# Quantised feed-forward kernel: three of eight blocks of the hidden activations are turned by DMA instead of TensorE, and work moves between VectorE, ScalarE and GpSimd

**Profile.** The page is one execution under the profiler, slowest core; times in us unless marked ns, Lnnn a source line. Parts: engine busy times, 40 slices in busy tenths (PEclk is TensorE's granted clock), DMA queues, the critical chain, the costliest instruction groups (busy, mean ns, idle before and its releaser), DMA issues.

```text
span 106.9 us, 2653 instructions
## 1 busy us (share of the span) xinstructions
PE 95.3 (89%) x773; PEld 67.7 (63%) x773; DVE 92.6 (87%) x270; ACT 83.4 (78%) x112; POOL 46.1 (43%) x56
## 2 busy tenths in 40 slices
PE   4975685969799999999999999999999999798990
PEld 1433363646567777777777777776777776566770
DVE  5267879899699998998999999989999999599981
ACT  4026979398898988989797979797979797996710
POOL 6577706542525352625262525352535344435400
PEclk9999999999999999999999999999999999999999
DMA  0997465555713854275328343843314140403025
GB/s 11 305 300 242 161 232 172 156 140 112 227 24 76 269 61 118 52 192 174 101 51 272 88 104 77 234 128 76 94 53 108 39 122 25 135 12 107 0 98 196
DMA packets 21731, 13.75 MB, mean 129 GB/s; under 512 B 11668, under 2 KB 20980, under 8 KB 21724
## 3 DMA queue, kind: packets, MB, share of 16 engines
q1 hardware_dynamic: 21244, 13.05, 43.3%
q0 software_dynamic: 336, 0.62, 1.8%
q10 hardware_dynamic: 144, 0.00, 0.1%
HBM read 7.34 MB, written 4.62 MB: 112 GB/s over the span
## 4 chain that ended last, share of the span: by engine, by line
PE 49%; DMA 12%; DVE 9%; issue 8%; ACT 7%; POOL 7%; SPq 3%; POOLq 1%; ACTq 0%; DVEq 0%
PE h_ps L417 15%; PE gt_ps L442 8%; PE y_ps L406 8%; PE yt_ps L458 7%; PE o_ps L458 7%; POOL mix_rows L334 6%; DMA mix_samples<-in_cond_w,cond_col 5%; DMA mix<-mix_dram 3%; ACT g L798 3%; ACT g_t L807 3%; PE h_ps L458 3%; DVE g_max L593 2%; DMA y_turned<-y_int 2%; DMA mix_dram<-mix_samples 2%; PE h_ps L476 2%
## 5 line engine op out<-in xcount | busy, mean ns | idle before, releaser
L356 POOL TENSOR_SCALAR g_mag<-g,g_inv 128x1024 f32<-128x1024 f32 x31 | 34.7, 1119 | 46.5 <-DVE g_inv L611 46.5
L593 DVE TENSOR_REDUCE g_max<-g 128x1 f32<-128x1024 f32 x32 | 38.8, 1212 | 0.8 <-ACT g L798 0.7
L798 ACT ACTIVATE g<-h_ps,h_scale 128x1024 f32<-128x1024 f32 x32 | 36.0, 1125 | 0.6 <-PE h_ps L417 0.6
L417 PE MATMUL h_ps<-w_t,y_t 128*128 128x512 bf16 x128 | 32.9, 379 | 0.6 <-ACT w_t L826 0.6
L807 ACT ACTIVATE g_t<-gt_ps 128x1024 bf16<-128x1024 f16 x29 | 29.8, 1028 | 2.7 <-PE gt_ps L442 2.4
L406 PE MATMUL y_ps<-x_all,mix 128*128 (+1 forms) x64 | 17.0, 387 | 3.0 <-ACT mix L821 1.1
L442 PE MATMUL gt_ps<-ident,g_mag 128*128 128x128 f16 x240 | 18.3, 219 | 1.2 <-ACT g_t L807 0.6
L442 PEld LDWEIGHTS gt_ps<-ident,g_mag 128*128 128x128 f16 x240 | 15.7, 98 | 4.1 <-POOL g_mag L356 1.8
L417 PEld LDWEIGHTS h_ps<-w_t,y_t 128*128 128x128 bf16 x128 | 11.2, 98 | 8.5 <-ACT w_t L826 0.8
L782 ACT ACTIVATE y_int<-y_ps,y_inv 128x256 int16<-128x256 f32 x26 | 10.9, 470 | 6.0 <-DVE y_inv L575 6.0
L458 PE MATMUL yt_ps<-w_t,g_t 128*128 128x256 bf16 x112 | 14.5, 273 | 0.0
(11 more groups left out here) (79 smaller groups left out, 72.2 us busy)
## 6 DMA issues: line engine op xcount, KB each, us to landing
out<-x_all SPq DMA_DIRECT2D x15, 256.0 KB, 2.2
x_all<-in_x SPq DMA_DIRECT2D x7, 512.0 KB, 3.6
w_in<-in_w SPq DMA_DIRECT2D x2, 512.0 KB, 4.4
w_in<-in_w SPq DMA_DIRECT2D x4, 256.0 KB, 3.3
x_all<-in_x SPq DMA_DIRECT2D x2, 256.0 KB, 4.9
mix_dram<-mix_samples SPq DMA_DIRECT2D x1, 384.0 KB, 2.9
mix<-mix_dram SPq DMA_DIRECT2D x24, 16.0 KB, 1.7
out<-x_all SPq DMA_DIRECT2D x2, 128.0 KB, 1.9
```

The lines of the kernel that those rows point to most:

```text
L356: nc.gpsimd.tensor_scalar(g_mag[:, k, :], g[:, k, :], g_inv[:, k:k + 1], MAGIC, ALU.mult, ALU.add).then_inc(g_mag_ready, 1)
L417: ins = nc.tensor.matmul(h_ps[k % 2][:, n * HALF:(n + 1) * HALF], y_t[:, k // 2, (k % 2) * D + c * P:(k % 2) * D + (c + 1) * P], w1_t[:, c ...
L593: nc.vector.tensor_reduce(g_max[:, k:k + 1], g[:, k, :], AX.X, ALU.max, apply_absolute_value=True).then_inc(g_max_done, 1)
L798: nc.scalar.activation(g[:, k, :], h_ps[k % 2][:, :], ACT.Gelu_apprx_tanh, scale=h_scale[:, k:k + 1]).then_inc(g_ready, 1)
```

**Old kernel.**

- time, median of 3 (lowest to highest): 108.84 us (108.58 to 109.83)
- time of the profiled execution: 108.67 us
- its span: 106.9 us
- TensorE (PE) busy: 95.3 us, 89%
- VectorE (DVE) busy: 92.6 us, 87%
- ScalarE (ACT) busy: 83.4 us, 78%
- GpSimd (POOL) busy: 46.1 us, 43%
- granted TensorE clock: 1.0 of full speed throughout
- chain that ended last: PE 49%, DMA 12%, DVE 9%, issue 8%, ACT 7%, POOL 7%

**Reference program.**

```python
def act_quant(x):
    scale = 127.0 / clip(max(abs(x), axis=-1), EPS)
    return clip(round(x * scale), -128.0, 127.0) / scale

def weight_quant(w):
    scale = 1.0 / clip(mean(abs(w)), EPS)
    return clip(round(w * scale), -1.0, 1.0) / scale

def bitlinear(x, w):
    return einsum('bsd,hd->bsh', act_quant(x), weight_quant(w))

y = einsum('bct,bcd->bdt', x, weights[conditions])
h = gelu(bitlinear(y, w1))               # tanh form
out = x + bitlinear(h, w2)
```

**Patch.**

- Of tiles 2 to 27, TensorE turns five of eight blocks of g. The other three (384 columns) GpSimd writes as bf16 integers (g_q) in a second pass over g_mag, and a DMA transpose puts them into g_t. The copy by ScalarE has 640 columns in place of 1024 for these tiles.
- The cast of a turned pair to bf16 (y_t) moves from VectorE to ScalarE, two steps after that pair's rounding: in a step with k = 0 or 2 ScalarE casts a pair, then does GELU, the copy, and the rounding of the next pair. Before, ScalarE rounded in the steps with k = 1 or 3 and VectorE cast two steps later, between two other operations.
- Four output scales (two of the pair's rows for h, two tiles' for the result) come from one VectorE operation in every second tile, in place of one operation each for the pair and for each tile.
- TensorE mixes ahead of the down product. SyncE issues four more transposes in a quad, and stores of four tiles in place of two. Two more tiles' mixing matrices are gathered directly (DIRECT = 8).

```diff
-    DIRECT = 6
+    DIRECT = 8
     RING = 4
     TURNED = 3
+    HALVED = 2, 28
+    GROUPS = 4
+    SPLIT = 5 * P
...
+        g_q = sb("g_q", [P, RING, H - SPLIT], BF16)
...
+        def y_at(pair, scales, e=0, count=2):
+
+            at = 4 * (pair % GROUPS) + e
+            return scales[:, at:at + count]
+
+        def g_at(tile, scales):
+
+            at = 4 * ((tile // 2 + 2) % GROUPS) + 2 + tile % 2
+            return scales[:, at:at + 1]
...
+        def halved(s):
+
+            return not isinstance(s, int) or HALVED[0] <= s < HALVED[1]
...
+            def turn_half(s, k):
+
+                sp.wait_ge(g_q_ready, s + 1 - HALVED[0])
+                sp.wait_ge(g_q_ready, s + 1 - HALVED[0])
+                sp.sem_inc(turn_issued, 1)
+                sp.dma_start_transpose(g_t[:, k, SPLIT:H].rearrange("p (c q) -> p c q", q=P),
+                                       g_q[:, k, :]).then_inc(g_turned_in[k], 16)
...
-            with sp.Fori(1, QUADS // 2 - 1) as i:
-                for parity in range(2):
-                    quad = 2 * i + parity
-                    turn_pair(2 * quad, 0)
-                    store(2 * quad - 4)
-                    sp.wait_ge(x_in, 16 * quad + 32)
-                    load_x(QUAD * (quad + 2), QUAD).then_inc(x_in, 16)
-                    turn_pair(2 * quad + 1, 1)
-                    store(2 * quad - 3)
-                    sp.wait_ge(y_ready, 2 * quad + 2)
-                    load_mix(quad + 2, parity)
-            for quad in range(QUADS - 2, QUADS):
-                for n in range(2):
-                    turn_pair(2 * quad + n, n)
-                    store(2 * quad - 4 + n)
-            for pair in range(TILES // 2 - 4, TILES // 2 - 1):
-                store(pair)
-            for tile in (TILES - 2, TILES - 1):
-                sp.wait_ge(o_free, tile + 1 + len(o_of))
-                sp.dma_start(out_rows[:, tile:tile + 1, :], x_tiles[:, tile:tile + 1, :]).then_inc(stored, 16)
-            sp.wait_ge(stored, 16 * (TILES // 2 + 1))
+            turn_half(2, 2)
+            turn_half(3, 3)
+
+            for quad in range(1, QUADS - 1):
+                turn_pair(2 * quad + 2, 0)
+                if quad + 3 < QUADS:
+                    sp.wait_ge(x_in, 16 * quad + 48)
+                    load_x(QUAD * (quad + 3), QUAD).then_inc(x_in, 16)
+                turn_half(QUAD * quad, 0)
+                if quad + 2 < QUADS:
+                    load_mix(quad + 2, range(SPT // 2))
+                turn_half(QUAD * quad + 1, 1)
+                turn_pair(2 * quad + 3, 1)
+                if quad >= 2:
+                    store(QUAD * (quad - 2), QUAD)
+                turn_half(QUAD * quad + 2, 2)
+                if quad + 2 < QUADS:
+                    load_mix(quad + 2, range(SPT // 2, SPT))
+                turn_half(QUAD * quad + 3, 3)
...
+            def whole_half(k):
+
+                nc.gpsimd.tensor_scalar(g_q[:, k, :], g_mag[:, k, SPLIT:H], -MAGIC, 1.0,
+                                        ALU.add, ALU.mult).then_inc(g_q_ready, 1)
+
+            for s in range(3):
+                pool.wait_ge(g_inv_ready, s + 1)
+                round_tile(s, s)
+            pool.wait_ge(g_mag_ready, 3)
+            whole_half(2)
+            pool.wait_ge(g_inv_ready, 4)
+            round_tile(3, 3)
+            pool.wait_ge(g_mag_ready, 4)
+            whole_half(3)
+
+            scaled, rounded = pool.alloc_register("scaled"), pool.alloc_register("rounded")
+            pool.reg_mov(scaled, QUAD + 1)
+            pool.reg_mov(rounded, QUAD + 1)
+            with pool.Fori(0, QUADS // 2 - 1):
+                for odd in (1, 0):
+                    for k in range(QUAD):
+                        pool.wait_ge(g_inv_ready, scaled)
+                        pool.reg_add(scaled, scaled, 1)
+                        round_tile(QUAD * odd + k, k)
+                        pool.wait_ge(g_mag_ready, rounded)
+                        pool.reg_add(rounded, rounded, 1)
+                        whole_half(k)
...
-                for c in range(HK):
+                for c in range(SPLIT // P if halved(s) else HK):
...
+                if halved(s):
+                    pe.wait_ge(g_turned_in[k], 16 * quad + 16)
...
-            def step(i, k, stage1_n=None, parity=0):
-                s = QUAD * i + k
-                up(s, k, 2 * i + k // 2)
-                down(s - 4, k)
+            def step(quad, k, stage1_n=None, parity=0):
+                s = QUAD * quad + k
+                up(s, k, quad)
                 if stage1_n is not None:
-                    mix_pair(i + 1, parity, stage1_n)
+                    mix_pair(quad + 1, stage1_n, parity)
+                down(s - 4, k, quad - 1)
...
-                    dve.wait_ge(y_turned_in, 16 * (pair + 1 - TURNED))
-                    nc.vector.tensor_copy(y_t[:, n, :], y_turned[:, n, :]).then_inc(y_t_ready, 1)
...
+            def out_scales(p4, e=0, count=4):
+
+                nc.vector.tensor_tensor(y_at(p4, out_scale, e, count), y_at(p4, unit, e, count),
+                                        w_means[:, e:e + count], ALU.mult).then_inc(scales_ready, 1)
...
             with dve.Fori(0, QUADS // 2 - 1) as i:
-                for quad in (2 * i + 1, 2 * i + 2):
-                    for n in range(2):
-                        stage1_step(quad, 2 * n, 2 * quad + 2 + n, n)
-                        step(quad, 2 * n + 1)
-
-            copy_pair(2 * QUADS - 1, 1)
-            pair_h_scale(1)
+                for odd in (1, 0):
+                    quad = 2 * i + 2 - odd
+                    for k in range(QUAD):
+                        if k % 2 == 0:
+                            pair_scales(2 * quad + 2 + k // 2, 2 * (1 - odd) + k // 2)
+                        finished(quad, k, odd)
+                        tile_scales(QUAD * quad + k, QUAD * odd + k)
+                        if k % 2 == 1:
+                            out_scales(2 * (1 - odd) + k // 2)
...
+            def cast_pair(n, landed):
+
+                act.wait_ge(y_turned_in[n], 16 * landed)
+                nc.scalar.activation(y_t[:, n, :], y_turned[:, n, :], ACT.Copy).then_inc(y_t_ready[n], 16)
...
+                columns = SPLIT if halved(s) else H
+                nc.scalar.activation(g_t[:, k, 0:columns], turned[:, 0:columns], ACT.Copy,
+                                     bias=-HALF_OFFSET).then_inc(g_t_ready, 1)
+
+            def step(quad, odd, k, rounds):
+                s = QUAD * quad + k
+                if k == 0:
+                    cast_pair(1, quad)
+                elif k == 2 and rounds:
+                    cast_pair(0, quad)
+                gelu(s, k, 2 * quad + k // 2, 2 * odd + k // 2)
                 copy_turned(s - 2, (k - 2) % RING)
+                if rounds:
+                    round_pair(2 * (quad + 1) + k // 2, 2 * (1 - odd) + k // 2)
...
+            spread(3, range(SPT))
```

More of the change, by code:

```diff
@@ L172, in adaln_ffn @@
         y_int_ready = sem("y_int_ready")
-        y_turned_in = sem("y_turned_in")
+        y_turned_in = [sem(f"y_turned_in{n}") for n in range(2)]
         turn_issued = sem("turn_issued")
-        y_t_ready = sem("y_t_ready")
+        y_t_ready = [sem(f"y_t_ready{n}") for n in range(2)]
         h_ready = sem("h_ready")
@@ L181, in adaln_ffn @@
         g_t_ready = sem("g_t_ready")
+        g_q_ready = sem("g_q_ready")
+        g_turned_in = [sem(f"g_turned_in{k}") for k in range(RING)]
         y_max_done, y_step_done = sem("y_max_done"), sem("y_step_done")
-        g_max_done, g_step_done, o_scale_done = sem("g_max_done"), sem("g_step_done"), sem("o_scale_done")
+        g_max_done, g_step_done = sem("g_max_done"), sem("g_step_done")
         o_ready = sem("o_ready")
@@ L224, in load_x, with load_mix @@
                 return sp.dma_start(x_tiles[:, bass.ds(first, count), :], x_rows[:, bass.ds(first, count), :])
[L226 to L242, removed]
+            def load_mix(quad, samples):
+                sp.wait_ge(y_ready, 2 * quad - 2)
+                for j in samples:
+                    rows = mix_dram.rearrange("(n j) c d -> j c n d", j=SPT)[j][:, QUAD * quad:QUAD * (quad + 1), :]
+                    diag = mix[quad % 2][C * j:C * j + C, :].rearrange("c (k p) -> c k p", k=QUAD)
+                    sp.dma_start(diag[:, :, C * j:C * j + C], rows).then_inc(mix_in[quad % 2], 16)
             def turn_pair(pair, n):
@@ L249, in turn_pair, with store @@
                 sp.dma_start_transpose(y_turned[:, n, :].rearrange("p (c q) -> p c q", q=P),
[L250 to L255, removed]
+                                       y_int[:, n, :]).then_inc(y_turned_in[n], 16)
+            def turn_half(s, k):
[4 more added lines that the diff above has]
+                                       g_q[:, k, :]).then_inc(g_turned_in[k], 16)
+            def store(first, count):
+                sp.wait_ge(o_free, first + count + len(o_of))
+                sp.dma_start(out_rows[:, bass.ds(first, count), :],
```

(145 more changed lines are left out.)

134 lines of the change are left out of this document (41 added, 93 removed).

**After the run.** The edit cost 36.6% of the run time.

The changed kernel takes 149.0 us (median of 4 runs, 147.97 to 149.5) against 108.7 us before (median of 4 as well): a ratio of 1.366 (95% interval 1.354 to 1.379), 40 us slower. The span of the profiled execution is 147.7 us.

The account below looks back on a forecast made before the run. The prediction took ScalarE's loop of rounding, transpose and cast as the bound, 5.65 us a pair against 5.23: 108.8 + 5 - 1, with some queueing, gave 112.8 us, range 107.5 to 116.5.

Parts of the forecast that it names:

- the sum: Whole kernel: 108.8 us, plus 5 for ScalarE's slower pairs (5.65 us against 5.23), minus 1 in the last quad, plus some queueing.
- queueing: SyncE's in-order queue: other transposes, holding it 1.2 us each, may delay the pair's; 0.5 us less or 2 us more.
- ScalarE's loop: Each pair: cast 0.55, GELU 1.00, copy 0.65, rounding 0.84, issue 0.1, landing 2.5: 5.65 us against 5.23.
- The saving on TensorE: Three fewer turned blocks save 0.17 us a tile, 0.34 a pair, 4 us over the loop's 12 pairs.
- The 1 us that the sum took off for the last quad: Last quad: shorter copies left and fewer VectorE operations, first products unchanged: about -1 us.

**Why the prediction was wrong, point by point.**

**The direction was right, the size was not.** Forecast were 112.8 us with a range to 116.5, measured 149.0: a loss of 40.3 us where 4.1 were expected.

**What the sum left out is the main cause: the place of the loads of the mixing matrices in SyncE's queue.** Before, all four loads of a quad were issued with only a pair's transpose and a store close ahead of them, and the first mix that reads them came 8.4 us after their first issue (61.07 to 69.50). The change put two of them behind the third transpose of g of the quad, where they need that tile's row maximum, two GpSimd passes, and its transpose (1.20 us) issued first, though they read nothing of it. Their issue (60.56) came 3 us after TensorE had begun to wait (57.6). With the four loads put back at the head of SyncE's loop body and nothing else changed, the kernel took 124.8 us in place of 149.0: 24.2 of the 40.3 us. The same move in a kernel without any transposes of g took 141.95 us to 118.85, 23.1 us. The late loads, not the number of transposes, are the main cause: in the first comparison all 39 transposes stay.

**Why a wait grows to 6 us a quad.** The late mix and the next late loads hang on one chain (start times in us): mix (44.70), the down product and the turn behind it, ScalarE's copy and the pair's rounding (49.57), the pair's transpose (50.50), cast (53.57), GELU (54.11), row maximum (55.24), two GpSimd passes (57.40 and 58.69), a transpose of g (59.31), the loads (60.56), and the next late mix (63.07). So the lateness isn't made up from one quad to the next: 18.3 us a quad against 10.5. Without transposes of g the chain is shorter, from the mix over two roundings and pairs' transposes to the loads, and a quad took 17.2 us. The prediction read the diff of SyncE's list and allowed for queueing (up to 2 us more in all), but asked only what might hold back the pair's transpose; it didn't ask the same of every other command in the list, with the time at which its result is needed.

**The clock is part of it.** The granted clock was 1.00 ahead of the wait, 0.63 over the wait of 5.5 us and 0.50 (1.2 GHz, the lower level) over the 5.8 us of work behind it. With the wait filled with products of zeros it stayed at 1.00, and a quad took 16.3 us in place of 18.3: 2.0 us a quad are the clock's. They are a part of the 24.2 us and not beside them, as without the waits for mix the mean clock is 0.96, against 0.87. The prediction had no wait of TensorE in it, so it had no clock either. The Trainium skill, in TensorE: Matmul & The Clock Gate, section HAM oscillation — how this bites in real kernels, describes a product loop whose clock falls in every wait for a DMA, and advises to restructure the loop, with more products ahead of a wait, so that TensorE keeps its clock. This trace agrees with the first half: half clock behind each of the five waits.

**ScalarE's loop was rightly seen, and did not set the time.** The prediction said that rounding, transpose and cast of a pair, two steps apart, take 5.65 us whatever TensorE saves, and that this loop bounds the kernel. With the mix loads first and no transposes of g, a pair took 5.90 us, by the terms of the same sum (cast 0.54, GELU 1.00, copy 0.90 for 1024 columns, rounding 0.84, issue 0.10, landing and start of the cast 2.52), and the kernel 118.85 us. Each term was within 0.1 us of its estimate, the copy apart, which has 1024 columns there. With 640 columns a copy took 0.58 us from start to start (43.40 to 43.98, with the mix loads first) against 0.65 in the sum; that would make the loop 5.6 us, an estimate, as no kernel had the short copies and an undisturbed loop. In the kernel as changed rounding, transpose and cast are steps of the longer chain above, which sets the time, and the cast waits for its transpose 1.8 us at most. So most of the 40 us did not come from this loop by itself. The direction was no mere luck, as the kernel stays slower, at 118.85 us, where this loop alone bounds it (with copies of 1024 columns).

**Queueing was under-sized too.** The prediction gave it 2 us at most. With the loads first and the transposes of g kept, the pair's transpose still stood behind a transpose of g and the loads (issued at 62.13, its input ready by 60.25), the cast waited up to 4.7 us, and the kernel took 124.8 us, 6 us more than with neither those transposes nor the shorter work on TensorE and ScalarE. What held the pair's transpose there was above all the issue of the four loads themselves, 2.0 us and once 3.2, late because of the transpose of g ahead of them. Giving the cast one step more brought 10.8 us, to 114.0 us; the cast then waits for 0.8 us in all.

**The saving on TensorE.** The prediction put it at 0.17 us for a tile; the turn of five blocks takes 0.27 to 0.28 us from start to start (69.91 to 70.19) in place of 0.45, so it is real. It reached the end of no kernel: even the best, with the loads first and the cast later, needs 11.8 us a quad against 10.5 before, with less work for TensorE. The 1 us that the sum took off for the last quad was never measured by itself.

**What stays open.** Of the 40.3 us, the loads' place is 24.2, and 10.8 more come back with the later cast. The last 5.3 us (114.0 against 108.7) weren't taken apart. In that kernel TensorE waits for the cast (6.0 us in all) and ScalarE for the turn (10.1 us), and three effects are seen in it without a run that separates them: the cast stands ahead of TensorE's product with too little room, transposes of g land late (its chain has one of 3.9 us and one of 4.1, where the median is 2.6), and VectorE's small operations are stretched (below).

**What to carry to other kernels.**

In an in-order queue every command inherits the waits of all commands ahead of it. When new commands go into such a list, write down for each old one behind them when it can be issued now and when its result is needed; a load that nothing holds back belongs ahead of the commands that wait. It isn't free there: four loads took 2.0 us to issue, and with them at the head of the loop body a pair's transpose stood behind them. No run here tried a third place. And a step that hands data to another engine and takes it back through a DMA is a loop with a fixed time (here 5.9 us a pair), whatever the busy shares say: count the work between hand-over and return.

**What the runs showed of the hardware.**

- A transpose holds SyncE's queue as long for three blocks as for four: 1.18 us (median of 26) for 384 columns, 1.19 us (median of 13) for 512. Four more in a quad are 4.7 us of the queue, beside 10.5 us that a quad took before.
- What holds one DMA holds those behind it on the same issuing engine: the load at 60.56 follows the transpose at 59.31 + 1.20, though its own condition had long been met. The Trainium skill says so in DMA: Bandwidth & Descriptors, section Anatomy of one DMA — SWDGE (gpsimd) path: the DMA engines themselves don't wait on semaphores, the issuing sequencer does, before dispatch. This trace agrees.
- A VectorE operation on 128x2 float32 took 0.17 us with GpSimd idle (65.90) and up to 0.63 us while GpSimd worked. Two rows of the timeline after the change:

```profile
72.39 1.12 POOL L368 TENSOR_SCALAR g_mag<-g,inverse 128x1024 f32<-128x1024 f32 x1 [1.33 <-DVE inverse L632]
...
72.91 0.63 DVE L602 TENSOR_SCALAR unit<-top 128x2 f32<-128x2 f32 x1
```

It ends (73.54) with GpSimd's pass (73.51), as does the one at 53.74 (54.37 and 54.35). With the loads first and the cast later, the median of its 16 calls is 0.63 us, before the change 0.17. The Trainium skill, in GPSIMD Engine Reference, section Specifications, says that GpSimd shares its SBUF interfaces with VectorE, in contention with two-port modes and operations with two SBUF inputs. The trace fits; which mode the operation ran in, it doesn't show, and what the longer operation costs the kernel wasn't measured.
